# Attention and feed-forward on eight cores: first scores ahead of V's projection, dummy matmuls, and steps shifted by half

## What was changed

Twelve dummy matmuls (`stay_awake`) stand where V's projection of batch 0 and the transposes of batch 1's x stood; one of the 17 at the start is dropped. The transposes of x and V's projection follow the first scores of step 0, and batch 1's V those of step 1. A step now computes the second head's maxima scores of the step before and the first head's of its own, each beside a half of the exponential's scores; then the transposes of the maxima, of two steps back; then PV. LAG is 3 instead of 2, with all that is counted from it. On VectorE, ScalarE and GpSimd a few operations and weight loads change places.

```diff
--- before.py
+++ after.py
@@ -49,11 +49,12 @@
 INT_EXACT = 2048.0
 SQ_COLS = DK * FF // 4
 SQ_STEPS = 3 + 2 + 2
-WARM_UPS = 17
+WARM_UPS = 16
+FILLERS = 12
 TWO_ONES = float.fromhex("0x1.0078000000000p-7")
 SILUS = 4
 DOWN_LAG = 3
-LAG = 2
+LAG = 3
 CTX_TERMS = 5
 
 
@@ -358,14 +359,14 @@
             ints = [w[:] for w in w16]
             pool.wait_ge(q_stacked[0][0], 16 * 3)
             pool.wait_ge(q_stacked[0][1], 16 * 3)
-            load_weights(ints, w16_loaded, 16, (0, 1))
+            load_weights(ints, w16_loaded, 16, (0,))
             weight_low("o")
             pool.wait_ge(bo_loaded, 16)
             add_bo(0)
             add_bo(1)
             pool.wait_ge(k_stacked[1], 16 * 3)
             pool.wait_ge(q_stacked[1][0], 16 * 3)
-            load_weights(ints, w16_loaded, 16, (2,))
+            load_weights(ints, w16_loaded, 16, (1, 2))
             sum_squares()
             rstd_of(2)
 
@@ -545,9 +546,9 @@
             stats_of(0, 0)
             dve.wait_ge(ctx_hi[0], 1)
             nc.vector.tensor_tensor(ctx_l[0][:], ctx_raw[0][:], ctx_h[0][:], ALU.subtract).then_inc(ctx_lo[0], 1)
-            context_weight_low("k", 0)
             normalise(0, 0)
-            context_weight_low("k", 1)
+            for k in range(DK):
+                context_weight_low("k", k)
             weight_low("q")
             xt_low(0, XT_BANK[0])
             k_low(0)
@@ -558,7 +559,6 @@
             for k in range(DK):
                 context_weight_low("v", k)
             normalise(1, 1)
-            k_low(1)
 
 
             for s in range(STEPS):
@@ -570,6 +570,8 @@
                 reduce_max(s)
                 if s == 0:
                     xt_low(1, XT_BANK[1])
+                if s == 1:
+                    k_low(1)
                 if s == 3:
                     q_low(1, 0)
             dve.wait_ge(ot_hi, NT)
@@ -701,9 +703,9 @@
             place(act, q_stack[0], q_h[0], LOW_HIGH, q_part(0, 0), q_stacked[0][0])
             weight_high("v", w_loaded["vo"])
             k_high(1)
+            weight_high("o", w_loaded["vo"])
+            weight_scaled("o")
             act.wait_ge(pads_ready, 2)
-            v_copy(0)
-            xt_high(1, XT_BANK[1])
 
             for s in range(END + 1):
                 for n in range(QUADS, NB * QUADS):
@@ -715,15 +717,15 @@
                     act.wait_ge(ot_ready, NT)
                     nc.scalar.activation(ot_h[0][:].rearrange("p k t -> p (k t)"), bank(TURN_BANK),
                                          ACT.Copy).then_inc(ot_hi, NT)
-                if 0 < s <= STEPS:
-                    copy_max(s - 1)
+                if 2 <= s < STEPS + 2:
+                    copy_max(s - 2)
                 if s == 1:
-                    weight_high("o", w_loaded["vo"])
-                    weight_scaled("o")
+                    v_copy(1)
                 if LAG <= s < STEPS + LAG:
                     exp_pair(s - LAG)
                 if s == 0:
-                    v_copy(1)
+                    xt_high(1, XT_BANK[1])
+                    v_copy(0)
                 if s == 2:
                     q_high(1, 0)
             for t in range(NT):
@@ -840,24 +842,30 @@
                 last = nc.tensor.matmul(bank(SCORE_BANK[s % 2] + e)[:, N * k:N * (k + 1)],
                                         k_stack[b][half(e), at(p), P * k:P * (k + 1)],
                                         q_aug[s % AUGS][half(e), :], start=True, stop=True)
-                if e == 0 and k == NT - 1:
+                if e == 1 and k == NT - 1:
                     last.then_inc(pair_scored, 1)
 
             def scores(s):
 
-                maxima, pair = s < STEPS, LAG <= s < STEPS + LAG
-                for e in range(2):
-                    if maxima:
-                        max_ready(s, e)
-                    if pair and e == 0:
-                        pair_ready(s - LAG)
-                    for h in range(NT):
-                        if maxima:
-                            score_max(s, e, h)
-                        if pair:
-                            score_pair(s - LAG, 1 - e, h)
-                    if e == 0 and 0 < s <= STEPS:
-                        transpose_max(s - 1)
+                second, first, pair = 0 < s <= STEPS, s < STEPS, LAG <= s < STEPS + LAG
+                if second:
+                    max_ready(s - 1, 1)
+                if pair:
+                    pair_ready(s - LAG)
+                for h in range(NT):
+                    if second:
+                        score_max(s - 1, 1, h)
+                    if pair:
+                        score_pair(s - LAG, 0, h)
+                if first:
+                    max_ready(s, 0)
+                for h in range(NT):
+                    if first:
+                        score_max(s, 0, h)
+                    if pair:
+                        score_pair(s - LAG, 1, h)
+                if 2 <= s < STEPS + 2:
+                    transpose_max(s - 2)
 
             def weigh_values(n, k):
 
@@ -972,6 +980,12 @@
                             if m == len(terms) - 1 and f == FT - 1:
                                 last.then_inc(y_ready, 1)
 
+            def stay_awake(passes):
+
+                for n in range(passes):
+                    nc.tensor.matmul(bank(MAXIMA_BANK)[:, 0:N], w_h["k"][:, 0, 0:P], w_h["k"][:, 0, :], start=True,
+                                     stop=True)
+
             pe.wait_ge(consts_ready, 4)
             for n in range(WARM_UPS):
                 nc.tensor.matmul(bank(VP_BANK[0])[:, 0:P], ident[:], ident[:], start=True, stop=True)
@@ -980,8 +994,7 @@
             for c in range(DK):
                 project_q(0, c)
             project_k(1)
-            project_v(0)
-            transpose_x(1, XT_BANK[1])
+            stay_awake(FILLERS)
 
             def feed_forward(split):
                 gate_up(0, 0, split)
@@ -1009,7 +1022,9 @@
             for s in range(END):
                 scores(s)
                 if s == 0:
-                    project_v(1)
+                    transpose_x(1, XT_BANK[1])
+                if s < NB:
+                    project_v(s)
                 if 0 < s <= DK:
                     project_q(1, s - 1)
 
@@ -1018,7 +1033,7 @@
                 if s == OUT_STEP:
                     for t in range(NT):
                         transpose_o(0, t)
-                if s == STEPS + 1:
+                if s == STEPS + LAG - 1:
                     for t in range(NT):
                         project_o(0, t)
                 for n in range(NB * QUADS):
```

## What the kernel has to compute

```python
def attn(tokens, context):                      # 16 heads of 16
    Q, K, V = heads(tokens @ Wq), heads(context @ Wk), heads(context @ Wv)
    scores = einsum('bhnd,bhmd->bhnm', Q, K) * 16 ** -0.5
    out = einsum('bhnm,bhmd->bhnd', softmax(scores), V)
    return merge(out) @ Wo + bo
def ffn(x):                                     # weights int32 / 127, hidden 768
    return (silu(x @ wg.T) * (x @ wu.T)) @ wd.T
x = x + attn(layernorm(x), ctx_768)             # x 16x256x256, ctx 16x256x192
x = x + ffn(layernorm(x))
```

## Baseline

| what | value |
|---|---|
| time before, median of 3 | 82.46 us (81.95 to 83.05) |
| the profiled execution's own time | 81.39 us |
| its span, slowest core | 79.6 us (cores 75.2 to 79.6) |
| busy on the slowest core: PE, DVE, ACT, POOL | 70.4, 54.3, 46.2, 38.1 us |
| neg_max<-banks, the reduce of VectorE (L473) | x32, mean 693 ns |
| exponential of ScalarE (L655) | x16, mean 1024 ns |
| core 4, start of steps 6 and 12 (first L807 matmul) | 27.97 and 37.32 us |
| core 4, VectorE busy in 28 to 32 us | 3.75 us |
| granted clock, mean of cores 0 to 7 | 1.000, 0.978, 0.978, 0.978, 1.000, 0.986, 0.928, 1.000 |

### Profiler output for the unedited kernel

One profiled execution on the slowest core, in us unless ns is written; L12 is line 12 of the kernel. 1 busy time (PEld: TensorE's weight loads), 2 busy tenths in 40 slices (PEclk: granted clock), 3 DMA queues, 4 the chain that ended last, 5 costly groups with the idle time before them and its releaser, 6 DMA issues.

```text
span 79.6 us, 1637 instructions; the slowest of 8 cores (75.2 to 79.6 us)
## 1 busy us (share of the span) xinstructions
PE 70.4 (88%) x611; PEld 43.6 (55%) x611; DVE 54.3 (68%) x123; ACT 46.2 (58%) x88; POOL 38.1 (48%) x44
## 2 busy tenths in 40 slices
PE   1999599299999979999999999999999989999900
PEld 1999266163353533344345443665788877888400
DVE  4426858854573499988989995395869972495530
ACT  3432476423181797988998899759081664464400
POOL 5975044507008900799999999821003946000000
PEclk9999999975555699999999999999999999999997
DMA  0779982643799513097000000000000000031022
GB/s 2 218 160 209 258 234 106 231 111 123 78 117 176 93 67 132 1 104 101 4 0 4 0 8 0 0 0 0 4 8 0 0 0 0 0 101 39 0 71 69
DMA packets 5385, 5.63 MB, mean 71 GB/s; under 512 B 480, under 2 KB 4704, under 8 KB 5376
## 3 DMA queue, kind: packets, MB, share of 16 engines
q1 hardware_dynamic: 3712, 3.87, 17.2%
q0 software_dynamic: 1376, 1.31, 12.3%
q10 hardware_dynamic: 288, 0.33, 1.2%
HBM read 4.59 MB, written 0.52 MB: 64 GB/s over the span
## 4 chain that ended last, share of the span: by engine, by line
PE 64%; DVE 12%; DMA 6%; ACT 5%; POOL 4%; issue 4%; DVEq 0%; POOLq 0%; ACTq 0%
PE banks L807 12%; PE banks L955 9%; PE banks L878 7%; DMA wk_raw<-in_wk 6%; PE banks L969 5%; PE banks L786 5%; PE banks L765 5%; PE banks L820 4%; PE banks L823 3%; PE banks L891 3%; DVE xn L424 2%; PE banks L754 2%; DVE x L509 2%; DVE stats L400 2%; PE banks L775 2%
## 5 line engine op out<-in xcount | busy, mean ns | idle before, releaser
L473 DVE TENSOR_REDUCE neg_max<-banks 128x2 f16<-128x512 f32 x32 | 21.1, 693 | 6.8 <-PE banks L807 6.8
L655 ACT ACTIVATE probs<-banks 128x1024 f32<-128x1024 f32 x16 | 16.4, 1024 | 0.2 <-PE banks L840 0.2
L807 PE MATMUL banks<-k_stack,q_stack 64*128 64x256 f16 x64 | 13.1, 299 | 0.4 <-ACT q_aug L649 0.4
L840 PE MATMUL banks<-q_aug,k_stack 64*128 64x256 f16 x64 | 12.5, 282 | 0.2 <-ACT q_aug L649 0.2
L328 POOL TENSOR_TENSOR w_sq<-w_sq 128x1536 f32<-128x1536 f32 (+2 forms) x4 | 9.7, 2427 | 0.3
L955 PE MATMUL banks<-xt_h,w 128*128 128x256 f16 x48 | 9.2, 273 | 0.1
L955 PE MATMUL banks<-xt_l,w 128*128 128x256 f16 x48 | 9.2, 273 | 0.0
L878 PE MATMUL banks<-probs,v_pad 128*32 128x256 f32 x128 | 9.0, 386 | 0.1
L649 ACT ACTIVATE q_aug<-banks 128x256 f16<-128x256 f32 x16 | 6.1, 384 | 4.1 <-PE banks L823 4.0
L328 POOL TENSOR_TENSOR w_sq<-w 128x1536 f32<-128x1536 f16 x3 | 8.3, 2752 | 0.2
L977 PE MATMUL banks<-ident 128*128 128x128 f32 x34 | 6.5, 377 | 1.7 <-POOL ones L296 1.7
(11 more groups left out here) (106 smaller groups left out, 126.5 us busy)
## 6 DMA issues: line engine op xcount, KB each, us to landing
x<-in_x SPq DMA_DIRECT2D x2, 256.0 KB, 6.2
wvo_raw<-in_wvo SPq DMA_DIRECT2D x1, 512.0 KB, 8.6
k_stack<-k_h SPq DMA_DIRECT2D x4, 128.0 KB, 2.3
out<-x SPq DMA_DIRECT2D x4, 128.0 KB, 2.5
w<-in_wg POOLq DMA_DIRECT2D x1, 384.0 KB, 7.8
w<-in_wu POOLq DMA_DIRECT2D x1, 384.0 KB, 9.3
w<-in_wd POOLq DMA_DIRECT2D x1, 384.0 KB, 5.1
ctx_raw<-in_ctx_t ACTq DMA_DIRECT2D x1, 256.0 KB, 4.3
```

Of the source, the lines that this page charges most:

```text
L473: nc.vector.tensor_reduce(neg_max[s % NEG_MAXES][:, :, HALF * e], bank(MAX_BANK[e]).rearrange("q (h k) -> q h k", h=NT), AXX, ALU.max, neg ...
L655: nc.scalar.activation(probs[b][:, p].rearrange("k e j q -> k e (j q)"), banks[:, first:first + 2, :], ACT.Exp).then_inc(pair_exp, 1)
L807: last = nc.tensor.matmul(bank(MAX_BANK[e])[:, N * h:N * (h + 1)], q_stack[b][half(e), at(p), P * h:P * (h + 1)], k_stack[b][half(e), at(p ...
L840: last = nc.tensor.matmul(bank(SCORE_BANK[s % 2] + e)[:, N * k:N * (k + 1)], k_stack[b][half(e), at(p), P * k:P * (k + 1)], q_aug[s % AUGS ...
```

## A guess before measuring

TensorE was taken to set the pace around the change, with the slowest core's clock fall the largest item. From 82.5 us, - 3.0 + 0.7 - 0.9 + 0.6 gave 79.9 us, between 77.2 and 82.9.

## On the chip

Slower: a run takes 3.2% more time than it did.

The kernel became slower: a median of 84.68 us (84.10 to 85.09) against 82.20 us (81.60 to 83.05), a ratio of 1.0321 with a 95% interval of 1.0206 to 1.0437. The profiled execution took 84.1 us, its slowest core 82.3 us. Runs in which one die's cores were over 1% behind the other's at a lower clock, or that took over 1.5% more than the fastest of their kernel, are left out of every ratio, while medians and ranges are of all runs unless it is said that they are of the runs that compare.

A forecast was written before the change was run, and what follows sets the result against it.

The forecast's parts named there:

- side by side scores: In the steady steps, saving one change of tile shape: 0.08 us over eleven steps, a gain of 0.9 us.
- The start: First scores run near 16.0 us, but VectorE can't use this and is some 0.7 us behind by step 5.
- The lag: A lag of three puts batch 0's output projection one step later: a loss of about 0.6 us net.
- The clock: Dummy matmuls in TensorE's early pause keep the clock up on most cores: about 3 of 3.9 us gained.
- The strongest way to the other side: Pauses at first maxima drop slowest core's clock, later output projection adds a step: 83.5 us; over 2% slower had chance 0.14.

## Looking back

### Why the prediction was wrong

The prediction was 79.9 us, a gain; measured were 84.68 us against 82.20, a loss of 3.2% (interval 2.1 to 4.4%). The attention runs in 16 steps, one for each pair of heads; PV is the product with V, and VectorE copies its result to `o_t` and divides it into `o_n`.

**The main cause, which the prediction left out.** VectorE's copies of PV and its divisions were not shifted when TensorE's scores were shifted by half a step. They stand behind a reduce whose scores TensorE now computes only at the start of the step whose PV, or transposes, wait for them. On a core with full clock TensorE waited 3.9 us for them within the steps; with these operations alone moved between the two reduces of the step before, the waits vanished and the kernel took 80.83 us, 0.9905 of the old one instead of 1.0321. With only the copies moved it took 82.14 us. And the old kernel, given the same late order and nothing else, took 84.19 and 85.37 us in its two comparable runs, beside 81.10, and showed the same six waits. The Trainium skill ("PSUM — Partial Sum Buffer", section "Engine vs sequencer instructions") says that VectorE's queue is strict FIFO; the trace agrees, for the copy of a PV that had ended by 29.47 us started at 30.44, behind the reduce that had begun at 29.84.

**The step that failed: "side by side scores save one change of tile shape ... I count 0.08 us over eleven steps, 0.9 us".** This is the gain that was counted for the scores of a step standing side by side. The prediction weighed TensorE's work in a step against VectorE's 1.46 us and did not follow one step's order on both engines. The steps without a copy did fall to 1.46 us, from 1.55, but those with a copy rose to 2.15. From the start of step 6 to that of step 16 the old kernel took 15.53 us (27.97 to 43.50) and the new one 19.20 (27.96 to 47.16): a loss of 3.7 where 0.9 was to be gained. With the order mended, seven steps take 10.70 us (first PV at 27.98, eighth at 38.68), 1.53 each, so side by side scores are worth 0.02 us a step, not 0.08. VectorE is then the limit: it works without a pause from 33.31 to past 45 us and needs 3.04 us for two steps, 1.52 each. The 1.46 us of the prediction were its busy time (3.75 of 4 us) and left out the short gaps between its instructions; and the old step, put at 1.56 us, was 1.55.

**The start.** It was said that VectorE can't use the early scores and would be 0.7 us behind by step 5. In direction that held: a lead of 2.07 us at the first scores had shrunk to 0.30 at step 4 and to nothing at step 6, and VectorE began the reduces of step 4 at 25.98 against 25.52 before. With the start alone in the old kernel, the time was 1.0215 of the old one (1.0033 to 1.0397), while the output projection of batch 0 came neither earlier nor later on full-clock cores (45.75 to 46.33 us against 45.83 to 46.35).

**The lag, put at 0.6 us net, was undersized.** From the start of step 16 to the output projection of batch 0 the old kernel took 2.50 us and the new one 3.85, 1.35 more. With the lag of three alone in the old kernel that projection came 1.5 us later on cores with full clock, though its two comparable runs, 80.78 and 81.05 us beside 81.10, show no loss on the slowest core.

**The clock, put at 3 us of gain, was right in its mechanism and too large.** The dummies do keep the clock: no core fell to 1.2 GHz between 16 and 20 us, against four of eight before and six of eight in the changed kernel without them. That kernel took 86.07 us instead of 84.68, but not beside each other, so the size is not settled by it. In the profiled executions the slowest core ended 1.8 us behind one that was hardly disturbed, instead of 3.9: a gain of 2.1 us, not 3. This too is the figure of one execution each: in the other three of the changed kernel the slowest core was 2.7 to 3.7 us behind the fastest, and in twelve comparable ones of the old kernel 1.9 to 5.5. Six cores fell later, between 24 and 32 us. In steps 3 to 5 TensorE waits for the reduces and for `q_aug`: it was busy 3.8 of the 6 us from 22 to 28 us on core 2, whose clock then fell (and on core 3, whose clock did not), against 5.6 on core 4 before. With the start alone changed it was also 5.6, and no core fell there; none did with the lag alone; with only VectorE's order mended five of eight still did. So these falls come with the half step, alone or together with the other two; which, was not tested. In the Trainium skill ("TensorE: Matmul & The Clock Gate", part 1) the throttled clock is the default, which activity releases; the trace agrees: on core 6 before, TensorE was busy 2.46 of 4 us from 12 to 16 us, the granted clock was 0.62 in the next 4 us and 0.50 in those after, and 1.00 again from 28 us on, after matmuls without a pause. Cores 4 and 7 had the same 2.5 of 4 us and kept the full clock.

**The strongest way to the other side** named the clock and the later step, with 83.5 us. Both happened, but they are not what turned the sign: with both still there and only VectorE's order mended, the kernel was no slower than the old one.

In sum, between core 4 before and core 3 after, both with full clock through the steps, the output projection comes 5.0 us later: nothing at step 6, 3.7 from the waits in the steps, 1.35 from the lag. 4.8 of it reaches the end (80.5 against 75.7), less 2.1 from the clock on the slowest core: 2.7 us, the difference of the spans 82.3 and 79.6. Even without the waits the forecast gain was out of reach: with the order mended the ratio was 0.9905, where 79.9 of 82.5 us would be 0.968.

### What to carry to other kernels

When one engine's loop is shifted by part of a step, every in-order engine that feeds or empties its buffers has to be shifted too: write down one step's order on both engines and ask, for each copy, behind which operation it stands and when that one's input is now made. Busy time per step bounds the gain only if no such ring of waits closes between the engines. An early start is worth only what the next stage can take up: look at when a later step begins, not at when the first does.

### What the runs showed of the hardware that was not expected

The clock fell to half in a stretch without a long pause: on core 2 of the changed kernel TensorE was busy 1.20, 1.09 and 1.49 us of three times 2 us from 22 us on; its clock was 0.76 in the last of these and 0.50, that is 1.2 GHz, in the 2 us after. No single idle time of TensorE in that stretch was over 0.7 us, on this core as on core 3, which has nearly the same course and kept its clock. Why one core falls and the next does not stayed open.

In the changed order the scores for the maxima and those for the exponential, on separate halves of the rows, start within 0.02 us of each other, and each lasts its usual 0.27 to 0.28 us: on core 3 two such pairs started at 29.42, 29.43 and 29.53, 29.55 us. The old kernel had that already; putting all four pairs of a step in a row saved 0.09 us in the steps without a wait.
